# Macaron block, one core: low-rank factors in 128 rows, two banks for the terms, another order at the beginning

### What does this kernel compute?

```python
def _layernorm(x, axis=-1, eps=1e-05):
    m = jnp.mean(x, axis=axis, keepdims=True)
    v = jnp.var(x, axis=axis, keepdims=True)
    return (x - m) / jnp.sqrt(v + eps)

def _matmul_lora(x, w, a, b, scale=1.0):          # rank 16
    out = jnp.einsum('bsd,hd->bsh', x, w)
    return out + jnp.einsum('bsr,hr->bsh', jnp.einsum('bsd,rd->bsr', x, a), b) * scale

def ffn(x):                                       # model width 512, hidden width 1376
    gate = _matmul_lora(x, gate_w, gate_a, gate_b)
    up = _matmul_lora(x, up_w, up_a, up_b)
    return _matmul_lora(_silu(gate) * up, down_w, down_a, down_b)

x = x + 0.5 * ffn(layernorm(x))                   # x: 1024 tokens of 512, float32
x = x + attention(layernorm(x))                   # 32 heads, causal, low-rank queries and keys
x = x + 0.5 * ffn(layernorm(x))
```

### What was edited?

The factors LP and LT get 128 rows, the rows beyond 48 set to zero at the start. The terms alternate between banks 2 and 3 from the tenth on, and gate and up keep one bank each (0 and 1). At the beginning the first three terms come ahead of the transposes of x, ScalarE normalizes two of the four tiles of x, the first gate and up blocks do their high-by-high matmuls first and the ones with low parts last, and the transposes of the identity go from 44 to 60, with 8 more behind those of x.

```diff
-WARM = 44
+WARM, KEPT_WARM = 60, 8
+        shift = sb("shift", [P, CT])
-                LP = sb("LP", [LROWS, LP_WIDTH], F32R, stage)
-                LT = sb("LT", [LROWS, 2, LT_WIDTH], F32R, stage)
+                LP = sb("LP", [P, LP_WIDTH], F32R, stage)
+                LT = sb("LT", [P, 2, LT_WIDTH], F32R, stage)
...
-            if c == 0:
-                return bank[(2 + t) % 4]
-            return bank[(3, gu_bank(0, HT - 2, 1), gu_bank(0, HT - 1, 0), gu_bank(0, HT - 1, 1))[t]]
-        def gu_bank(c, j, i):
-            return (2 * (c * HT + j) + i) % 3
+            return bank[(2 + t) % 4]
         def delta_bank(d):
-            return bank[{1: 0, 2: 1, 3: 2, 5: 4, 6: 5, 7: 6, 8: 7}.get(d, 3)]
+            return bank[(3, 0, 1, 2, 3, 4, 5, 6, 7)[d] if d < 9 else 3 - d % 2]
...
             def delta(d):
...
-                if d == 9:
-                    pe.wait_ge(s_full, 5)
-                if d >= 10:
-                    pe.wait_ge(s_full, d)
+                if d in (9, 10):
+                    pe.wait_ge(s_full, d - 5)
+                if d >= 11:
+                    pe.wait_ge(s_full, d - 1)
...
             def gate_or_up(n, c, j, i):
...
                 if n == 0 and c == 0 and j == 0:
-                    pe.wait_ge(s_wlo0, i + 1)
+                    pe.wait_ge(s_whi, i + 1)
                     pe.wait_ge(s_full, i + 2)
+                    pe.wait_ge(s_xhi[0], CT)
...
-                if i == 0 and m >= 2:
-                    pe.wait_ge(s_mul[n], m - 1)
-                if i == 1 and m >= 1:
-                    pe.wait_ge(s_silu[n], m)
-                if n == 0 and m == 1 and i == 0:
-                    pe.wait_ge(s_full, 4)
-                b = bank[gu_bank(c, j, i)]
-                for k in range(KD):
-                    for w, x in ((0, 0), (0, 1), (1, 0)):
+                if m >= 1:
+                    pe.wait_ge((s_silu, s_mul)[i][n], m)
+                b = bank[i]
+                if n == 0 and c == 0 and j == 0:
+                    order = [(k, w, x) for w, x in ((0, 0), (1, 0), (0, 1)) for k in range(KD)]
+                else:
+                    order = [(k, w, x) for k in range(KD) for w, x in ((0, 0), (0, 1), (1, 0))]
+                for k, w, x in order:
+                    if n == 0 and c == 0 and j == 0 and k == 0:
+                        if w == 1:
+                            pe.wait_ge(s_wlo0, i + 1)
+                        if x == 1:
+                            pe.wait_ge(s_xlo[0], CT)
...
             def first_chunk():                       # TensorE
...
+                for d in range(3):
+                    delta(d)
                 for t in range(CT):
                     turn_x(0, 0, t)
-                for d in range(3):
-                    delta(d)
-                pe.wait_ge(s_xlo[0], CT)
+                for n in range(KEPT_WARM):
+                    pe.matmul(bank[2][:, 0:P], ident[:], ident[:], start=True, stop=True, is_transpose=True)
...
             def first_chunk():                       # ScalarE
...
                 lora_hi(0)
-                inputs_hi(0, 0)
-                for d in range(3):
-                    weight_hi(d)
+                for t in (CT - 2, CT - 1):
+                    act.wait_ge(s_shift, 1)
+                    nc.scalar.activation(XN[:, t, :], xres[:, t, :], ACT.Identity, bias=shift[:, t:t + 1],
+                                         scale=rstd[:, t:t + 1]).then_inc(s_xna, 1)
+                input_hi(0, 0, 0)
+                input_hi(0, 0, 1)
+                weight_hi(0)
+                input_hi(0, 0, 2)
+                input_hi(0, 0, 3)
+                weight_hi(1)
                 lora_hi(1)
+                weight_hi(2)
                 lora_hi(2)
...
             def first_chunk():                       # VectorE
                 nc.vector.memset(free_mark[:], 0.0).then_inc(s_y[0], CT)
+                nc.vector.memset(LP[:].bitcast(F32), 0.0).then_inc(s_zero, 1)
+                nc.vector.memset(LT[:].bitcast(F32), 0.0).then_inc(s_zero, 1)
...
-                normalize_tiles(0)
-                for t in range(CT - 1):
-                    input_lo(0, 0, t)
+                dve.wait_ge(s_rstd[0], 1)
+                nc.vector.scalar_tensor_tensor(shift[:], mv[:, 0:CT, 0], -1.0, rstd[:, 0:CT], ALU.mult,
+                                               ALU.mult).then_inc(s_shift, 1)
+                normalize_tiles(0, CT // 2)
                 weight_full(0)
-                input_lo(0, 0, CT - 1)
+                input_lo(0, 0, 0)
+                input_lo(0, 0, 1)
                 weight_full(1)
+                input_lo(0, 0, 2)
+                input_lo(0, 0, 3)
                 weight_full(2)
```

More of the change, by code:

```diff
@@ L178, in prog @@
         s_raw = [sem(f"s_raw{j}") for j in range(HT)]
+        s_zero = sem("s_zero")
         s_lphi = sem("s_lphi")
+        s_shift = sem("s_shift")
+        s_xna = sem("s_xna")
         s_lplo = sem("s_lplo")
@@ L493, in turn_x @@
             def turn_x(n, c, t):
-                pe.wait_ge(s_xn[n], c * CT + t + 1)
+                if n == 0:
+                    pe.wait_ge(*((s_xna, t - 1) if c == 0 and t >= CT // 2 else (s_xn[0], c * CT // 2 + t + 1)))
+                else:
+                    pe.wait_ge(s_xn[n], c * CT + t + 1)
                 for k in range(KD):
@@ L532, in gate_or_up @@
                 if n == 0 and c == 0 and j == 0:
-                    pe.wait_ge(s_wlo0, i + 1)
+                    pe.wait_ge(s_whi, i + 1)
                     pe.wait_ge(s_full, i + 2)
+                    pe.wait_ge(s_xhi[0], CT)
                 elif n == 0 and c == 0:
                     pe.wait_ge(s_wlo, 3 * (j - 1) + i + 1)
-                if i == 0 and m >= 2:
-                    pe.wait_ge(s_mul[n], m - 1)
-                if i == 1 and m >= 1:
-                    pe.wait_ge(s_silu[n], m)
-                if n == 0 and m == 1 and i == 0:
-                    pe.wait_ge(s_full, 4)
-                b = bank[gu_bank(c, j, i)]
-                for k in range(KD):
-                    for w, x in ((0, 0), (0, 1), (1, 0)):
-                        mm = pe.matmul(b[:], W[slot(j)][:, 2 * i + w, k * P:(k + 1) * P], XT[:, x, k, :],
-                                       start=(k == 0 and w == 0 and x == 0), stop=(k == KD - 1 and w == 1))
+                if m >= 1:
[3 more added lines that the diff above has]
+                    order = [(k, w, x) for w, x in ((0, 0), (1, 0), (0, 1)) for k in range(KD)]
+                else:
+                    order = [(k, w, x) for k in range(KD) for w, x in ((0, 0), (0, 1), (1, 0))]
[5 more added lines that the diff above has]
+                            pe.wait_ge(s_xlo[0], CT)
+                    mm = pe.matmul(b[:], W[slot(j)][:, 2 * i + w, k * P:(k + 1) * P], XT[:, x, k, :],
+                                   start=((k, w, x) == order[0]), stop=((k, w, x) == order[-1]))
                 mm.then_inc((s_gate, s_up)[i][n], 1)
@@ L591, in turn_next @@
                     pe.wait_ge(s_full, 3 * HT)
-                if t == 1:
-                    pe.wait_ge(s_mul[n], (c + 1) * HT - 1)
                 if t == 2:
@@ L841, in _, with input_hi @@
         def _(act):
+            def input_hi(n, c, t):
+                act.wait_ge(s_xt[n], c * CT + t + 1)
+                nc.scalar.copy(XT[:, 0, :, t * P:(t + 1) * P],
+                               x_bank(n, c, t)[:].rearrange("q (k h) -> q k h", k=KD)).then_inc(s_xhi[n], 1)
             def inputs_hi(n, c):
                 for t in range(CT):
-                    act.wait_ge(s_xt[n], c * CT + t + 1)
-                    nc.scalar.copy(XT[:, 0, :, t * P:(t + 1) * P],
-                                   x_bank(n, c, t)[:].rearrange("q (k h) -> q k h", k=KD)).then_inc(s_xhi[n], 1)
+                    input_hi(n, c, t)
             def lora_hi(j):
@@ L853, in lora_hi @@
                     act.wait_ge(s_delta, 3 * (j - 1))
-                nc.scalar.copy(LT[:, j % 2, :], WF[slot(j)][0:LROWS, 4, 0:LT_WIDTH]).then_inc(s_lthi, 1)
+                nc.scalar.copy(LT[0:LROWS, j % 2, :], WF[slot(j)][0:LROWS, 4, 0:LT_WIDTH]).then_inc(s_lthi, 1)
             def weight_hi(d):
@@ L866, in silu @@
                     act.wait_ge(s_mul[n], m - 1)
-                nc.scalar.activation(S[:, j % 2, :], bank[gu_bank(c, j, 0)][:], ACT.Silu).then_inc(s_silu[n], 1)
+                nc.scalar.activation(S[:, j % 2, :], bank[0][:], ACT.Silu).then_inc(s_silu[n], 1)
             def first_chunk():
@@ L873, in first_chunk @@
                 nc.scalar.activation(act_mark[:], free_mark[:], ACT.Silu).then_inc(s_act, 1)
+                act.wait_ge(s_zero, 2)
                 act.wait_ge(s_lp_in, 16)
-                nc.scalar.copy(LP[:], LPraw[:]).then_inc(s_lphi, 1)
+                nc.scalar.copy(LP[0:LROWS, :], LPraw[:]).then_inc(s_lphi, 1)
                 lora_hi(0)
-                inputs_hi(0, 0)
-                for d in range(3):
-                    weight_hi(d)
+                for t in (CT - 2, CT - 1):
```

(10 more changed lines are left out.)

### Where does the old version spend its time?

One profiled execution on the slowest core, in us unless ns is written; L12 is line 12 of the kernel. 1 busy time (PEld: TensorE's weight loads), 2 busy tenths in 40 slices (PEclk: granted clock), 3 DMA queues, 4 the chain that ended last, 5 costly groups with the idle time before them and its releaser, 6 DMA issues.

```text
span 932.8 us, 13300 instructions
## 1 busy us (share of the span) xinstructions
PE 890.5 (95%) x4767; PEld 710.1 (76%) x4767; DVE 553.3 (59%) x1511; ACT 464.0 (50%) x1182; POOL 239.0 (26%) x292
## 2 busy tenths in 40 slices
PE   7999999999858899999999999999998899999997
PEld 6677788887747677777877878778776688888886
DVE  5776652226867777777777777777776732232222
ACT  3322210002767888887888878888886200011000
POOL 3000403001445445345343454433531030000000
PEclk8999999999979999999999999999999999999999
DMA  9944320002201001111011110110200590001001
GB/s 306 372 197 186 136 97 1 0 1 100 76 0 46 20 27 46 46 46 35 12 47 46 46 46 1 46 46 27 70 25 1 239 426 12 0 1 46 1 1 45
DMA packets 17313, 68.15 MB, mean 73 GB/s; under 512 B 2080, under 2 KB 3632, under 8 KB 14432
## 3 DMA queue, kind: packets, MB, share of 16 engines
q1 hardware_dynamic: 17120, 66.94, 19.3%
q10 hardware_dynamic: 128, 0.37, 0.1%
HBM read 47.90 MB, written 19.40 MB: 72 GB/s over the span
## 4 chain that ended last, share of the span: by engine, by line
PE 84%; ACT 6%; DVE 5%; issue 2%; POOL 1%; DMA 1%; SPq 0%; DVEq 0%; POOLq 0%; ACTq 0%
PE bank L550 26%; PE bank L573 12%; PE bank L743 11%; PE bank L793 9%; PE bank L776 7%; PE bank L761 7%; ACT PR L996 2%; PE bank L706 2%; ACT SB L983 1%; PE bank L721 1%; PE bank L723 1%; PE bank L722 1%; PE bank L724 1%; PE bank L725 1%; PE bank L521 1%
## 5 line engine op out<-in xcount | busy, mean ns | idle before, releaser
L550 PE MATMUL bank<-XT,W 128*128 128x512 f32 x1056 | 252.5, 394 | 4.2 <-POOL W L409 2.6
L550 PEld LDWEIGHTS bank<-XT,W 128*128 128x128 f32 x1056 | 198.2, 189 | 48.1 <-issue 5.1
L996 ACT ACTIVATE PR<-PR,low 128x512 f32<-128x512 f32 (+3 forms) x256 | 142.3, 557 | 56.0 <-DVE low L1311 55.4
L867 ACT ACTIVATE S<-bank 128x512 f32<-128x512 f32 x44 | 26.3, 598 | 256.4 <-PE bank L550 256.4
L1121 DVE TENSOR_TENSOR H<-bank,S 128x512 f32<-128x512 f32 x44 | 30.4, 690 | 196.2 <-PE bank L550 196.2
L743 PE MATMUL bank<-KT,QH 128*128 128x512 f32 (+3 forms) x512 | 134.0, 343 | 2.3 <-DVE low L1311 2.3
L469 POOL TENSOR_TENSOR QF<-QF,SB 64x512 f32<-64x512 f32 x64 | 82.0, 1281 | 205.2 <-DVE SB L1300 202.7
L1311 DVE CUSTOM_DVE_ANT_0 PR<-bank,mask 128x512 f32<-128x512 f32 (+3 forms) x256 | 115.1, 485 | 8.8 <-PE bank L743 5.9
L761 PE MATMUL bank<-ident,PR 128*128 128x128 f32 x640 | 102.2, 275 | 9.0 <-DVE PR L1322 6.9
L573 PE MATMUL bank<-W,HH 128*128 128x512 f32 x352 | 109.8, 393 | 0.2 <-issue 0.2
L793 PE MATMUL bank<-WVO,OT 128*128 128x512 f32 x384 | 101.3, 401 | 1.2 <-DVE QF L1298 1.2
(11 more groups left out here) (111 smaller groups left out, 1132.3 us busy)
## 6 DMA issues: line engine op xcount, KB each, us to landing
w_scratch<-W SPq DMA_DIRECT2D x11, 1536.0 KB, 5.7
W<-w_scratch SPq DMA_DIRECT2D x11, 1536.0 KB, 19.7
PV<-in_pair_v SPq DMA_DIRECT2D x16, 576.0 KB, 3.9
WF<-in_ffn_w SPq DMA_DIRECT2D x10, 768.0 KB, 12.6
PQ<-in_pair_q SPq DMA_DIRECT2D x16, 448.0 KB, 4.7
out<-xres SPq DMA_DIRECT2D x2, 1024.0 KB, 4.2
xres<-in_x SPq DMA_DIRECT2D x4, 256.0 KB, 5.5
xres<-in_x SPq DMA_DIRECT2D x1, 1024.0 KB, 14.1
```

What stands on the lines that cost most here:

```text
L550: mm = pe.matmul(b[:], W[slot(j)][:, 2 * i + w, k * P:(k + 1) * P], XT[:, x, k, :], start=(k == 0 and w == 0 and x == 0), stop=(k == KD - ...
L996: nc.scalar.activation(PR[:, u % 4, i:i + N], PR[:, u % 4, i:i + N], ACT.Exp, bias=low[:, u % 4, q:q + 1], scale=-1.0, accum_out=sums[:, u ...
```

### How long did it take before?

| what | value |
|---|---|
| time, median of 3 runs | 937.17 us (935.69 to 938.99) |
| the profiled execution's own time | 934.55 us |
| its span | 932.8 us |
| TensorE matmuls busy | 890.5 us (95%) |
| VectorE / ScalarE / GpSimd busy | 553.3 / 464.0 / 239.0 us |
| share of the chain that ended last: TensorE / ScalarE / VectorE | 84% / 6% / 5% |
| mean granted clock of TensorE | 0.988 |

### What did the forecast say?

The prediction took the first 123 us, from about 41 us on, as bound by TensorE alone. Its terms 9 + 1.6 + 3.3 + 0.8 gave 14.7 us, cut to 13: 924 us, range 918.5 to 930.5.

### Did it help?

Run time went down by 1.7%.

The time after is 921.82 us, the median of 4 runs (920.26 to 922.33), against 937.07 us for the kernel before in the same job (935.69 to 938.99). The ratio is 0.9833, with a 95% interval of 0.9811 to 0.9855: 15.25 us less. The profiled execution took 921.34 us, its span is 919.6 us (932.8 before).

What follows compares the result with a forecast made beforehand.

Steps and rivals of the forecast that it cites:

- the rows: Hidden tiles: 128-row factors bring a tile from 10.38 to 9.26 us, 9 us over eight tiles.
- the earlier start: Beginning: first gate matmuls start near 15.8 us instead of 17.40, 1.6 us won.
- the clock: First gate block and products behind it: the clock holds instead of running at 0.50, 2.7 and 0.6 us won.
- The forecast's way to the other side: 128-row weight loads take 0.19 us instead of 0.13, no border gain, clock falls anyway: 940 us; slower given 0.02.
- The second bank: Bank 3: the 1.80 us wait for VectorE's read goes, about 1 us returns in the second tile; 0.8 in the sum.
- Banks of gate and up: Two banks for gate and up cost nothing: Silu (0.6 us) and product (0.7 us) fit beneath another block.
- The deduction: Whole sum of 14.7 us: VectorE or ScalarE may hold some back, so only 13 us comes off.

### Why was the prediction right, and where a step of it missed?

The forecast was 924 us with a range of 918.5 to 930.5, and the kernel took 921.82 us, 15.25 us below the kernel before. The direction, the size and the largest cause were right. Of the smaller terms two were too small and one was too large, and one of the two reasons given for the clock was wrong. These misses partly cancel, so the sum is closer than its terms. At the end of the changed part, from the kernel after and the same kernel reading 48 rows again, they come out as 8.7 us for the rows (forecast 9), 2.1 for the earlier start (1.6), 2.7 for the clock (3.3) and 1.9 for the waits behind them (0.8): 15.4 us, where the forecast's sum was 14.7.

**The main cause.** The largest single part of the gain is that the low-rank factors fill 128 rows. With 48 rows, the weight load did not run under the matmul before it where factor products and full-height products meet: it stood idle 0.35 us before factor products, and 0.24 us behind the wide one. With 128 rows in place of 48, a hidden tile fell from 10.38 to 9.31 us, with not one column computed less. Put into the kernel before by itself, this took 6.2 us off (ratio 0.9924, interval 0.9897 to 0.9951); taken out of the kernel after, it cost 7.5 us between medians of two jobs, or about 9 us by the ratios to the kernel before (0.9930 and 0.9833). At the end of the changed part, behind the last term, it is 8.9 and 8.7 us out of 15.3, and 1.1 us of the 8.9 is a shorter stretch at half clock in the first gate block (4.33 us against 5.46). The prediction put it at 9 us, from eight tiles of 1.1 us; it is seven tiles of 1.08 us (7.6 us), and about 1 us at the borders ahead of and behind them.

**What the cost hangs on.** With 64 rows read a tile took 10.39 us, just as with 48; with 96 rows 9.40, almost as with 128. It is a step between 64 and 96 rows. The Trainium skill, TensorEngine Tiling (Array Packing), § Key Properties, says that changing the tiling mode, not just the tile, drains TensorE, and § When to Use Tiling gives a contraction of up to 64 as the case for the mode of two row tiles; the place of the step agrees, though no run here shows what mode the array was in. The duration of a load does not explain it: a load of 48 rows took 187 ns and one of 128 rows 190 ns (medians between 40 and 100 us). The forecast's way to the other side, 0.06 us more for each load of 128 rows, was void for the same reason: its 0.13 us was a merged busy time of overlapping records and not the duration of a load. The Trainium skill, TensorE: Matmul & The Clock Gate, § LDWEIGHTS (loading the stationary operand), states that a load's time goes with its columns and not its rows; the 187 and 190 ns agree.

**The beginning.** The forecast had the first gate block start near 15.8 us; it started at 15.17, so 2.2 us were won and not 1.6. With 128 rows alone in the kernel before it started at 17.24, and in the kernel after without the added transposes at 15.38, so neither of these did it. It is the new order: ScalarE takes two of the four tiles of x, the terms come first and the low parts last. Before, the block followed GpSimd's low part of the weight, which ended at 17.31; after, it follows ScalarE's high part of x, which ended at 15.03. None of the three was run alone.

**The clock.** The forecast had 3.3 us from a clock that stays up. The first block fell from 5.46 to 2.97 us (2.5 us) and the eight products behind it from 1.24 to 0.84, half of which is the rows, so the clock gave 2.7 us. The reason given was half wrong: I had it from a shorter idle time and from the added transposes. With all the added transposes taken out again the clock still stayed at 1.00 and the time was 921.46 us. In the kernel before, TensorE had been idle for 2.66 us up to 11.4 us and 2.61 up to 17.4 us; with the terms moved ahead of the transposes of x and an earlier start these became 1.57 and 1.43 us even without the added ones. That the shorter idle time kept the clock up is argued, not shown: with one bank for the terms, two waits that also add up to 3.0 us (1.17 and 1.82) were followed by a fall.

**The second bank.** This term was too small. The forecast had the one wait of 1.80 us go and about 1 us come back. Both happened: 1.16 us stand before the first down products, which in the code wait for VectorE. But with one bank again in the kernel after, the changed part became 4.6 us longer and the time went to 925.14 us: 1.8 us of wait, 1.1 us in seven tiles (0.16 each, as the faster TensorE reaches the bank before VectorE has read it), and 1.5 us because the clock fell to 0.50 behind two waits, of 1.17 and 1.82 us. In the kernel before, the first of these was only 0.23 us, and the wait of 1.80 us had not been followed by a fall. The kernel with 128 rows alone shows the 0.16 us per tile too (9.47 us). So the second bank is worth 4.6 us beside the 128 rows. With 48 rows read, everything that changed behind the first blocks gave 1.9 us, so it is worth less there; it was not added to the kernel before alone.

**Banks of gate and up.** One bank each cost nothing, as forecast: TensorE's waits in the first 135 us, in the kernel after, are 1.5 us for the identity, 1.2 before the first down products and 0.6 for x, and none for Silu or for the product. No run undid this part alone.

**The deduction.** From a sum of 14.7 us the forecast took 1.7 us off for what VectorE or ScalarE might hold back. Neither held anything back once the tiles ran: the changed part became 15.3 us shorter and the median 15.25 us less. This step is most of the 2.2 us by which the forecast was too high. The profiled spans differ by 13.2 us only. The latents, the projections ahead of attention, hold 1.1 us of the gap: there the kernel after has 3.4 us at half clock, as four of the eight profiled kernels have. The other 1 us lies in attention (489.1 against 488.1 us, and 488.6 to 490.2 in the kernels with one part changed). Its cause stays open; the amount of half clock isn't it, for both have 13.7 us of that in attention.

### What carries over to other kernels?

Where short-contraction matmuls (up to 64 rows here) stand between full-height ones on a bound TensorE, look at the idle time of the weight load before and behind them; padding the operands with zero rows takes two memsets once (1.34 and 0.70 us, here while VectorE had nothing else to do yet) and gave 1.1 us for every six borders. A PSUM bank whose reader just keeps up becomes a wait when the writer gets faster, so change both together. Judge a change at the end of the stretch that it touches as well as by the span, because the latents and attention, which the change doesn't touch, took 515.2 to 518.0 us from one profile to another.

### What did the runs show of the hardware that I had not expected?

- The cost of few rows is a step: 10.39 us a tile with 48 and with 64 rows, 9.40 with 96, 9.31 with 128. The 0.09 us that is left at 96 shows as 0.02 to 0.03 us more in each block of 12 beside the products; its cause was not looked for.
- Two short waits of TensorE, 1.17 and 1.82 us with 3.0 us of matmuls between them (30.16 to 33.12 us), were followed by 3.4 us at half clock, and cost 1.5 us on top of themselves. Waits of 1.57 and 1.43 us with 3.1 us of matmuls between, ending at 10.84 and 15.38 us, were not followed by one. Each is one execution, and what separates the two stays open.
- The latents, which are the same instructions in all eight profiled kernels, take 27.1 us in four of them and 27.8 to 28.1 in the other four; all of the longer ones, and none of the shorter, show the clock at 0.50 for 3.4 us there.
